# Fourth layer of a recurrent kernel: one run of 78 expert tiles in place of two runs of 39, with the first weights of each tile brought by a transfer

**Trace summary.** The page is one execution under the profiler, slowest core; times in us unless marked ns, Lnnn a source line. Parts: engine busy times, 40 slices in busy tenths (PEclk is TensorE's granted clock), DMA queues, the critical chain, the costliest instruction groups (busy, mean ns, idle before and its releaser), DMA issues. The chain is left out here.

```text
span 925.0 us, 14405 instructions
## 1 busy us (share of the span) xinstructions
PE 685.1 (74%) x4255; PEld 512.8 (55%) x4255; DVE 602.0 (65%) x1677; ACT 378.8 (41%) x925; POOL 288.1 (31%) x300
## 2 busy tenths in 40 slices
PE   4889958671588739605995778899895489979980
PEld 2889844661466628505884646565563345546650
DVE  5566648646779821187657655798893569864954
ACT  2100124441464314203451434577674244536752
POOL 2353117251000056500100000254541067775651
PEclk9979958775799959956998789899997589999996
DMA  9993001221100041036301741123210033225214
GB/s 284 228 243 128 1 1 46 52 61 47 46 1 1 0 32 26 24 91 258 169 1 36 170 108 52 33 79 81 67 51 2 2 85 79 78 68 145 79 58 139
DMA packets 79562, 72.91 MB, mean 79 GB/s; under 512 B 9617, under 2 KB 73884, under 8 KB 78976
## 3 DMA queue, kind: packets, MB, share of 16 engines
q1 hardware_dynamic: 58880, 53.41, 21.3%
q0 software_dynamic: 7072, 12.38, 5.3%
q10 hardware_dynamic: 13536, 6.21, 3.1%
HBM read 42.83 MB, written 27.42 MB: 76 GB/s over the span
## 5 line engine op out<-in xcount | busy, mean ns | idle before, releaser
L1056 POOL DMA_INDIRECT ys<-work,back_to x101 | 102.4, 1014 | 73.3 <-issue 25.2
L2643 DVE TENSOR_REDUCE work<-banks 128x2 f32<-128x512 f32 x128 | 83.2, 683 | 14.2 <-PE banks L2634 13.6
L982 PE MATMUL banks<-weights,work 128*128 x156 | 85.5, 632 | 0.0
L2634 PE MATMUL banks<-work 96*128 96x256 bf16 x256 | 49.6, 278 | 9.8 <-DVE work L2643 4.3
L776 POOL DMA_INDIRECT xs<-t,idx x48 | 50.7, 1057 | 14.8 <-issue 12.5
L1336 POOL DMA_INDIRECT g<-rows,back_to x16 | 15.4, 961 | 122.3 <-DVE back_to L2054 117.8
L965 PEld LDWEIGHTS banks<-consts,work 128*128 128x128 f32 x156 | 18.1, 142 | 63.5 <-DVE work L3344 38.6
L975 PE MATMUL banks<-weights,work 128*128 x312 | 50.7, 285 | 0.3
L3047 PE MATMUL banks<-work 99*128 99x256 bf16 x256 | 48.8, 277 | 1.4 <-issue 1.1
L839 PE MATMUL banks<-consts,g 128*128 128x128 f32 x32 | 7.2, 415 | 48.3 <-DVE g L402 48.3
L975 PEld LDWEIGHTS banks<-weights,work 128*128 128x128 f32 x312 | 40.8, 190 | 2.4 <-issue 0.9
(11 more groups left out here) (492 smaller groups left out, 1913.9 us busy)
## 6 DMA issues: line engine op xcount, KB each, us to landing
weights<-in_w SPq DMA_DIRECT2D x1, 6668.0 KB, 19.6
xs<-zero SPq DMA_DIRECT2D x2, 2580.0 KB, 32.3
work<-xs ACTq DMA_DIRECT2D x78, 64.5 KB
weights<-in_w SPq DMA_DIRECT2D x1, 4569.5 KB, 35.8
weights<-in_r SPq DMA_DIRECT2D x1, 2950.5 KB, 26.1
weights<-in_w SPq DMA_DIRECT2D x1, 2124.5 KB, 12.2
ys<-zero SPq DMA_DIRECT2D x1, 2048.0 KB, 27.1
g<-ys SPq DMA_DIRECT2D x8, 256.0 KB, 4.5
```

What stands on the lines that cost most here:

```text
L982: pe.matmul(bank(mb + n % 4, F), self.hT[n % 4], self.w1[:, bass.ds(off[n] * (F // 128), F)], start=True, stop=True).then_inc(*self.prod1. ...
L1056: g.indirect_dma_start(self.ys[:, :], bass.IndirectOffsetOnAxis(ap=self.n.back_to[:, k:k + 1], axis=0), self.answer(n), None, bounds_check ...
L2634: ins = pe.matmul(ps[:, r * NS:(r + 1) * NS], q[0:self.ROWS, h * NS + r * 128:h * NS + r * 128 + 128], k[0:self.ROWS, h * NS:(h + 1) * NS] ...
L2643: v.tensor_reduce(self.mxb[:, 2 * h:2 * h + 2], self.n.bank(bank).rearrange("p (r n) -> p r n", r=2), AX, ALU.max, negate=True).then_inc(* ...
```

**Timings so far.**

- time, median of 3: 919.06 us (918.04 to 919.78)
- profiled execution: its own time, span: 926.34 us, 925.0 us
- busy: TensorE, VectorE, ScalarE, GpSimd: 685.1, 602.0, 378.8, 288.1 us
- granted TensorE clock, whole span: 0.858 of full speed
- the two expert stages: first product's start, last second product's start: 741.6, 901.45 us
- 780 to 800 us, first of the two stages: TensorE, VectorE, ScalarE, GpSimd busy of 20 us; clock; DMA share: 18.47, 18.12, 10.44, 15.43; 1.00; 0.31
- 860 to 880 us, second of the two stages, the same: 20.00, 19.62, 13.77, 13.02; 1.00; 0.27
- 720 to 740 us, ahead of them, the same: 6.64, 10.49, 1.72, 0.87; 0.59; 0.01
- first products of neighbouring tiles in the second stage start at: 854.34, 855.97 us
- indirect transfers of GpSimd in a row start at: 740.79, 742.07, 743.35 us

**Computes.**

```python
# in the half called attn (B tokens in all 2048, E=8, F=256, TOPK=2)
for e in range(E):
    h = jax.nn.silu(flat @ W1[e]) * (flat @ W3[e])
    out = out + cw[:, e:e + 1] * (h @ W2[e])          # cw: gates of the two chosen experts
...
# in the half called ffn (I=256, E=8, K=2, LIMIT=7, ALPHA=1.702)
def _swiglu(h):
    x_glu = jnp.minimum(h[..., ::2], LIMIT)
    x_lin = jnp.clip(h[..., 1::2], -LIMIT, LIMIT)
    return x_glu * jax.nn.sigmoid(ALPHA * x_glu) * (x_lin + 1.0)
...
def body(acc, ew):
    w1, b1, w2, b2, we = ew
    h = _swiglu(t @ w1 + b1)
    y = h @ w2 + b2
    return (acc + we[:, None] * y, None)
...
s = attn(xn); g = _silu(ffn(xn)); x = x + s * g
```

**Patch.**

- One stage, `TwinExperts`, works 78 tiles in one run: tiles 0 to 38 are those of `FfnExperts`, 39 to 77 those of `SiluExperts`.
- The first weights are no longer in SBUF. They stand in HBM by expert (`mlp1`, 516 columns with the bias as four columns; `w13`, 512 columns), and SyncE brings each tile's 128x516 or 128x512 block into a ring of four (264 KB or 262 KB). Rows are now issued by SyncE too, in the same loop. The second weights stay in SBUF.
- The first product is turned round: four matmuls with 128 columns of the weights as the stationary side and the rows as the moving side, so that the middle channels are on the partitions. The two transposes behind the middle function and their copies on ScalarE fall away, and the bias is a column added per partition.
- Biases and clips in the first 39 tiles are split: ScalarE adds the bias to two blocks, VectorE adds and clips the two others and then clips ScalarE's.
- Answers stand in a ring of 32 outside the work area; the reading back of the first 39 is put behind step 49 of the joint run, and `FfnGate` with it.
- The class `Experts` goes, and what `GeluExperts` (an earlier layer) took from it moves there, unchanged in what it does.

```diff
@@ W3, R3 @@
-      ("w13", 4096), ("w2", 2048), ("mlp1", 4096), ("mlp2", 2048)]
+      ("w2", 2048), ("mlp2", 2048)]
 R3 = [("ls1", 128), ("ls2", 128), ("halt_b", 2), ("step_b", 3), ("conv_w", 512),
-      ("gate_b", 8), ("mlp1_b", 4096), ("mlp2_b", 1024)]
+      ("gate_b", 8), ("mlp2_b", 1024)]
 
@@ Net @@
         self.w2, self.r2 = w2.on(w2s, 0), r2.on(w2s, w2.width)
         a = w3.width + r3.width
         self.beyond = wts[:, a:a + TOK + NT]
+        a += TOK + NT
+        self.expert_w = [wts[:, a + 516 * i:a + 516 * i + 516] for i in range(4)]
+        a += 4 * 516
+        self.answers = [wts[:, a + C * i:a + C * i + C] for i in range(32)]
         self.stats = sb("stats", [P, NT, 6])
@@ expert stages @@
-class FfnExperts(Experts):
...
-class SiluExperts(Experts):
...
+class TwinExperts(Stage):
+
+    FFN, TILES, RETURNS = 39, 78, 32
     ALPHA = 1.702
 
+    def __init__(self, n, ffn_at, mix_at, ffn_sources, mix_sources):
+        self.at, self.sources = (ffn_at, mix_at), (ffn_sources, mix_sources)
+        super().__init__(n)
+
     def setup(self):
+        n, wk = self.n, self.n.work
+        self.row_in = [n.sig(f"expert_in{u}", 16) for u in range(4)]
+        self.weights_in = [n.sig(f"expert_weights{u}", 16) for u in range(4)]
+        self.row_out = [n.sig(f"expert_back{u}", 16) for u in range(self.RETURNS // 4)]
+        self.to = n.sig("expert_to")
+        self.turned, self.xT, self.prod1, self.silu, self.a, self.prod2, self.y = (
+            n.sig(f"expert_{s}") for s in ("turned", "xT", "product1", "middle", "a", "product2", "y"))
+        self.linear, self.glu, self.clipped = n.sig("ffn_linear"), n.sig("ffn_glu"), n.sig("ffn_lin")
+        cut = lambda first, w: [wk[:, first + w * i:first + w * i + w] for i in range(4)]
+        self.rows, self.hT, self.first, self.second, self.sg, self.ab = (
+            cut(f, w) for f, w in ((0, C + 1), (516, C), (1028, 256), (2052, 256), (3076, 256), (4100, 256)))
+
+    def ffn(self, n):
+        return n < self.FFN
+
+    def returned(self, g):
+
+        every = len(self.row_out)
+        return self.row_out[g % every].at(sum(min(4, self.TILES - 4 * k) for k in range(g % every, g + 1, every)) - 1)
+
+    def done(self, n):
+
+        groups = -(-n // 4)
+        return [self.returned(g) for g in range(groups - len(self.row_out), groups)]
+
+    def answer(self, n):
+        return self.n.answers[n % self.RETURNS]
+
+    def mid(self, n):
+        return self.n.bank(2 + n % 4)
+
+    def offset(self, eng, n):
+
+        route, k = (1, n) if self.ffn(n) else (0, n - self.FFN)
+        return eng.value_load(self.n.routes[route][2][0:1, k:k + 1], min_val=0, max_val=7 * 128)
+
+    def sp(self):
+        n, sp = self.n, self.sync
+        for s in self.at[0]:
+            sp.wait_ge(*s)
+        for t in range(self.TILES + 2):
+            k = t - 2
+            if t < self.TILES:
+                if t == self.FFN:
+                    for s in self.at[1]:
+                        sp.wait_ge(*s)
+                off = self.offset(sp, t)
+                if t >= 4:
+                    sp.wait_ge(*(self.glu.at(t - 4) if self.ffn(t - 4) else self.prod1.at(t - 4)))
+                src, width = (n.ins["mlp1"], 516) if self.ffn(t) else (n.ins["w13"], 512)
+                sp.dma_start(n.expert_w[t % 4][:, 0:width], src[bass.ds(off, P), :]).then_inc(*self.weights_in[t % 4].up())
+            if k in (0, self.FFN):
+                for s in self.sources[k > 0]:
+                    sp.wait_ge(*s)
+            if k >= 0:
+                xs, r = (n.xs[3], k) if self.ffn(k) else (n.xs[2], k - self.FFN)
+                if k >= 4:
+                    sp.wait_ge(*self.turned.at(k - 4))
+                    sp.wait_ge(*self.to.at(k - 4))
+                sp.dma_start(self.rows[k % 4], xs[r * P:(r + 1) * P, :]).then_inc(*self.row_in[k % 4].up())
+            yield
+
+    def pe(self):
+        n, pe, bank = self.n, self.tensor, self.n.bank
+        off = {}
+
+        def turn(t):
+            if t < self.TILES:
+                if t >= 2:
+                    pe.wait_ge(*self.xT.at(t - 2))
+                pe.wait_ge(*self.row_in[t % 4].at(t // 4))
+                pe.transpose(bank(t % 2, 128), self.rows[t % 4][:, 0:C], self.c["ident"]).then_inc(*self.turned.up())
+
+        turn(0)
+        for t in range(self.TILES + 3):
+            m = t - 3
+            if t < self.TILES:
+                off[t] = self.offset(pe, t)
+            if m >= 0:
+                w = n.w3["mlp2" if self.ffn(m) else "w2"]
+                pe.wait_ge(*self.a.at(m))
+                if m >= 2:
+                    pe.wait_ge(*self.y.at(m - 2))
+                for f in range(2):
+                    ins = pe.matmul(bank(6 + m % 2, 128), self.ab[m % 4][:, f * 128:(f + 1) * 128],
+                                    w[:, bass.ds(off[m] * 2 + 128 * f, 128)], start=(f == 0), stop=(f == 1))
+                ins.then_inc(*self.prod2.up())
+            turn(t + 1)
+            if t < self.TILES:
+                if t >= 4:
+                    pe.wait_ge(*(self.glu.at(t - 4) if self.ffn(t - 4) else self.a.at(t - 4)))
+                pe.wait_ge(*self.weights_in[t % 4].at(t // 4))
+                pe.wait_ge(*self.xT.at(t))
+                for f in range(4):
+                    ins = pe.matmul(self.mid(t)[:, f * 128:(f + 1) * 128], n.expert_w[t % 4][:, f * 128:(f + 1) * 128], self.hT[t % 4],
+                                    start=True, stop=True)
+                ins.then_inc(*self.prod1.up())
+            yield
+
+    def act(self):
+        n, a, w3 = self.n, self.scalar, self.n.w3
+
+        def turned(t):
+            if t < self.TILES:
+                gain, bias = (w3["norm"], 0.0) if self.ffn(t) else (w3["ln2_g"], w3["ln2_b"])
+                if t >= 4:
+                    a.wait_ge(*self.prod1.at(t - 4))
+                a.wait_ge(*self.turned.at(t))
+                a.activation(self.hT[t % 4], n.bank(t % 2, 128), ACT.Identity, scale=gain, bias=bias).then_inc(*self.xT.up())
+                a.activation(n.back_to[:, t:t + 1], self.rows[t % 4][:, C:C + 1], ACT.Copy).then_inc(*self.to.up())
+
+        turned(0)
+        a.wait_ge(*self.A.now())
+        a.activation(n.scrap[:, :], n.scrap[:, :], ACT.Silu).then_inc(*self.A.up())
+        for t in range(self.TILES + 1):
+            m, u = t - 1, (t - 1) % 4
+            if m >= 0 and self.ffn(m):
+                if m >= 4:
+                    a.wait_ge(*self.a.at(m - 4))
+                a.wait_ge(*self.glu.at(m))
+                a.activation(self.sg[u], self.first[u], ACT.Silu, scale=self.ALPHA).then_inc(*self.silu.up())
+            turned(t + 1)
+            u = t % 4
+            if t < self.TILES:
+                if t >= 4:
+                    a.wait_ge(*self.a.at(t - 4))
+                a.wait_ge(*self.prod1.at(t))
+                if self.ffn(t):
+                    for f in (2, 3):
+                        ins = a.activation(self.second[u][:, (f - 2) * 128:(f - 1) * 128], self.mid(t)[:, f * 128:(f + 1) * 128],
+                                           ACT.Identity, bias=n.expert_w[u][:, 512 + f:513 + f])
+                    ins.then_inc(*self.linear.up())
+                else:
+                    a.activation(self.sg[u], self.mid(t)[:, 0:256], ACT.Silu).then_inc(*self.silu.up())
+            yield
+
+    def dve(self):
+        n, v = self.n, self.vector
+        off = {}
+        for t in range(self.TILES + 4):
+            m, u = t - 2, (t - 2) % 4
+            if self.ffn(t):
+                off[t] = self.offset(v, t)
+            if 0 <= m < self.TILES:
+                if m >= 4:
+                    v.wait_ge(*self.prod2.at(m - 4))
+                v.wait_ge(*self.silu.at(m))
+                if self.ffn(m):
+                    v.wait_ge(*self.clipped.at(m))
+                    v.scalar_tensor_tensor(out=self.ab[u], in0=self.second[u], scalar=1.0, in1=self.sg[u], op0=ALU.add,
+                                           op1=ALU.mult).then_inc(*self.a.up())
+                else:
+                    v.tensor_tensor(self.ab[u], self.sg[u], self.mid(m)[:, 256:512], ALU.mult).then_inc(*self.a.up())
+            u = t % 4
+            if self.ffn(t):
+                v.wait_ge(*self.linear.at(t))
+                for f in range(2):
+                    ins = v.tensor_scalar(self.first[u][:, f * 128:(f + 1) * 128], self.mid(t)[:, f * 128:(f + 1) * 128],
+                                          n.expert_w[u][:, 512 + f:513 + f], 7.0, ALU.add, ALU.min)
+                ins.then_inc(*self.glu.up())
+                v.tensor_scalar(self.second[u], self.second[u], 7.0, -7.0, ALU.min, ALU.max).then_inc(*self.clipped.up())
+            m = t - 4
+            if m >= 0:
+                if m % 4 == 0 and m >= self.RETURNS:
+                    v.wait_ge(*self.returned((m - self.RETURNS) // 4))
+                v.wait_ge(*self.prod2.at(m))
+                if self.ffn(m):
```

(160 more changed lines are left out.)

6 lines of the change are left out of this document (4 added, 2 removed).

**Estimate beforehand.** The order of transfers was taken to bound the last stage, one tile per round trip: 6.4 and 4.9 us, 39 x 11.3 = 441 us for 160.5, +280 us. Forecast 1199 us, range 1125 to 1260.

**Outcome.** New time over old: 1.3254, so slower.

| | before | after |
|---|---|---|
| time, median of 10 in the same comparison | 922.04 us (916.17 to 926.57) | 1221.15 us (1217.94 to 1225.39) |
| ratio, 95% interval | | 1.3254 (1.3216 to 1.3292) |
| span of the profiled execution, granted clock over it | 925.0 us, 0.858 | 1221.9 us, 0.725 |
| first 39 tiles: first product's start to the middle function of tile 39 | 741.6 to 833.0 | 742.9 to 1013.8 |
| other 39: that to the middle function of the last tile | 833.0 to 900.6 | 1013.8 to 1198.3 |

The kernel became a third slower, 299 us. All of it lies in the run of tiles: 455.4 us after, 159.0 before, 296.4 more, for 296.9 more of span. Ahead of it and behind it the two executions agree within 1.3 us. In the table a first tile takes 6.95 us after (270.9 / 39) for 2.34 before, one of the others 4.86 (184.5 / 38) for 1.78.

A forecast was written before the change was run, and what follows sets the result against it.

The forecast's parts named there:

- The tie: Last stage: rows t+1 are asked for only after `glu` (later `product1`) of tile t-1, one tile per full round trip.
- two issues: Round trip of a tile in the last stage: two transfer issues at 0.33 us.
- The size of the trip: Last stage: 6.0 to 6.8 us, say 6.4, for the first 39 tiles; 4.5 to 5.4, say 4.9, for the others.
- the row transfer: Round trip of a tile in the last stage: a row transfer of 1.97 us.
- The product: Round trip of a tile: first product of eight matmuls, 1.4 us (twice the 0.71 of four) to 2.07 at low clock.
- The two ScalarE pieces: Round trip of the first 39 tiles only: two ACT pieces of 0.41 us.
- the two VectorE pieces: Round trip of the first 39 tiles only: two DVE pieces of 0.285 us.
- The hand-overs: Round trip of a tile in the last stage: an estimated 0.3 us for hand-overs.
- The clock: Last stage: TensorE idles over half the time, so the clock should mostly be low.
- The weight transfers: Last stage: 264 KB of weights ahead of the rows in the same queue could add some tenths per tile.
- The way to the other side: Rows in time: GpSimd alone holds the stage, 110 indirect transfers at 1.28 us, about 896 us in all; faster 3%.

**Why the prediction was right, and which of its steps were off.**

**The main cause.** The kernel became slower because the order of SyncE's requests lets each tile start only after a whole round trip of the tile before. SyncE issues the weights of tile t, and behind them the rows of tile t-2, only after `glu`, VectorE's clip (for the other 39 tiles `product1`, the first product), of tile t-4; TensorE transposes the rows of tile t+1 ahead of the first product of tile t. So each first product waits for the one before to go through the clips, an issue, a transfer of 2.4 us and a transpose: 6.6 us from issue to issue at the least and 6.95 on the mean in the first 39 tiles, 4.86 in the others, for 2.34 and 1.78 before. The 78 tiles took 455 us for 159, and the kernel 1221 us for 922. With the rows asked for two steps earlier and nothing else changed it took 1022 us; with this order of requests put alone into the kernel before, which keeps its weights in SBUF, it took 1181 us. Both directions point at the order, not at the work. A second order, in which VectorE writes a tile's answer behind the clips of a later tile, cost another 84 us once the first was put right.

**The tie, predicted as one tile for each round trip: right.** The forecast was that rows t+1 are asked for only after the clip (later the product) of tile t-1, so that one tile takes one full round trip. The chain of waits after has the stations that the forecast listed, except that only one of its two issues stands in it by itself.

**The size of the trip: right in sum, with terms off in both directions.** Forecast were 6.4 and 4.9 us a tile, measured 6.95 and 4.86; the sum was 441 us for the run of tiles, measured 455. For the first 39 tiles the forecast gave a span of 6.0 to 6.8 us, though its own terms add up to 6.2 to 6.8 (and for the others to 4.8 to 5.5, where it gave 4.5 to 5.4). Most turns took 6.6 to 6.9 us; the mean lies higher by a few late landings. Among the other 39 a turn at the low clock took 5.33 us, and the mean is lower because the clock rose at times. The terms: the row transfer was sized at 1.97 us, as a row block landed before, and took 2.4 with a weight block ahead of it, at times up to 3.85. This term was too small. Of two issues at 0.33 us only that of the weights adds to the trip, since the transfer's time already counts the rows' own issue. The product was sized at 1.4 to 2.07 and took 1.74 at the low clock. The two ScalarE pieces were sized at 0.82 and took 0.63, the two VectorE pieces at 0.57 and took 0.62. The hand-overs, estimated at 0.3, came to 0.4. That the sum came within 14 us is in part luck: the slower landings about made up for the issue counted twice and the ScalarE pieces sized too high.

**The fixed part of a transfer.** Without weights ahead of it the 64.5 KB block of rows landed in 1.8 us, in the kernel before with the tie added and in the changed kernel without weight transfers. At the 271 GB/s that the queue of direct transfers had in the page before (53.41 MB in 21.3% of 925 us), its bytes would take 0.24, an estimate. The Trainium skill, "DMA: Bandwidth & Descriptors", section "Anatomy of one DMA", says for GpSimd's path that about 2 us of each transfer do not depend on its size and are mostly the wait for completion. The rows here are issued by SyncE and ScalarE, and their 1.8 us are near that figure; that this part does not depend on size no run here shows. In the kernel before, where rows were asked for several tiles ahead, the landing stood outside the steady chain; it is paid 78 times once each tile waits for its predecessor.

**The clock, predicted to be mostly low because TensorE would idle over half the time: right.** From 760 to 1000 us TensorE was busy for 117 of 240 us and the granted clock was 0.50 (1.2 GHz); among the other 39 tiles it was 0.63 on the mean. With the rows earlier and the answers first it was 1.00 (2.4 GHz) from 760 to 840. At the low level the first product took 1.74 us, at the high one 0.97, so the tie costs TensorE's speed as well. The Trainium skill, "TensorE: Matmul & The Clock Gate", section "HAM oscillation — how this bites in real kernels", tells of a like pattern, a wait for a transfer between short groups of matmuls that sends the clock down for the next group. The trace agrees, with its 0.50, though here the idle time was not all for rows: of 123 idle us in that stretch 66 ended with VectorE's answer and 55 with the rows. With the rows two steps earlier, when the loop held no transfer, the clock still was only 0.63 from 780 to 900.

**The weight transfers, named as some tenths a tile, but left out of the sum.** With 74 of them left out and every wait kept, the kernel took 1113 us, 108 less, or 1.4 a tile. Of these, 0.34 is the issue, which the forecast had counted, and 0.6 the rows' later landing, which its words allow and its sum did not hold. For the rest, some 0.4, the clock is the likely reason (0.86 for 0.63 among the other 39 tiles); it was not changed by itself. Even so 194 of the 299 us stayed, so the transfers are a contribution and not the cause.

**The way to the other side, 896 us if the rows were in time: wrong.** The forecast held that GpSimd's indirect transfers, at 1.28 us each, would then be the limit. With the rows asked for two steps earlier the kernel took 1022 us, because of a second tie that the forecast did not see: VectorE writes the answer of tile t-4 behind the clips of tile t, and TensorE needs that answer's bank for a second product that stands ahead of its next first product. That loop is 5.2 us at the low clock and was hidden behind the longer one: mending it alone gave 8 us (1214, one run), mending it after the rows gave 84 (938). With both mended the kernel is still 1.9% slower than before (1.0193, 1.0132 to 1.0255), so the change brought no gain here even without its ties. In the profiled executions what is left lies in the second 39 tiles (79.0 us for 67.6). GpSimd was not the limit there either: it was busy 40 of 80 us. Rows landing in 4 us at a DMA share of 0.71 are one likely reason; SyncE's program, with two issues and the reading of an offset in 1.58 us a tile and the reading back of the first 39 answers besides, is another. They were not tested apart.

**What to carry to other kernels.**

How far ahead a load runs is set by the order of requests and waits, not by the number of buffers alone: with rings of four everywhere, a load issued in the same in-order program behind a wait for a later stage of tile k-2 and needed ahead of the product of tile k-1 has a depth of one tile. For each in-order engine, walk from a product to the same product of the next tile through all the waits and add the durations; if a transfer's landing is on that walk, it is paid for every tile. When the longest such loop is mended, look for the next. The chain of waits shows only the longest; here the next one already stood in the groups of the same page, as 69.9 us in which TensorE's second product waited for VectorE's answer. It was worth 8 us before and 84 us after.

**What the runs showed of the hardware that was not expected.**

- A transfer of 64.5 KB landed in 1.8 us without weights ahead of it, in 2.4 us behind 258 KB, and in 4 to 4.6 us at times in the kernel with both orders put right, whose DMA share was 0.72 from 760 to 800 us, though that share leaves a quarter of the engines' time free.
- The first product turned round, as eight instructions with eight weight loads, was hardly dearer than two long ones: 0.97 us for 0.86 at the high clock, 1.74 for 1.72 at the low one.
- Issuing is not free: a direct transfer took 0.34 to 0.37 us of SyncE's program, and reading the offset of an expert into a register 0.42 us more in two pieces, so that with two transfers a tile SyncE needed 1.58 us for each.
